# Four mov_lo tiles and two ew tiles in a symmetric-gram graph kernel, and the inverse norms made by a guard and a power on GpSimd

## The chip, the cores and the metric

The kernel runs on one core of a Trainium2 chip. The metric is the time of one execution on the device in microseconds (us); lower is better. Three executions of the kernel before stand behind its time.

## What is computed

For each of 8 graphs (1024 nodes, 128 features) the reference does a pre-normed graph layer with a residual, and then a pre-normed stack of three cosine-weighted convolutions with another residual:

```python
h = jnp.maximum(_layernorm(x), 0.0)
x = x + relu(concat([h, einsum('bid,bij->bjd', h, adj) / degree]) @ W.T + b)   # layer 0
h = jnp.maximum(_layernorm(x), 0.0)
for i in range(3):                                   # the three convolutions
    h = h @ W_i + b_i
    norm = jnp.linalg.norm(h, axis=-1, keepdims=True)
    nh = h / jnp.maximum(norm, 1e-12)
    cos = jnp.einsum('bij,bkj->bik', nh, nh)         # 1024 x 1024, symmetric
    h = jnp.einsum('bpq,bqc->bpc', adj * cos, h)
    (relu after the last)
x = x + h
```

All products are wanted in float32 accuracy. The kernel reaches it by splitting an operand in a high part (fp32r) and a low part (what the high part misses), and adding three products.

## The kernel before

**Phases and slots.** The program is one long list of slots, 256 of them, written out by `Plan`. Eight slots (q = 0 to 7, one for each block of 128 rows) are a phase (f, g): f = 0 is the neighbour sum of layer 0 of graph g, f = 1, 2, 3 are the convolutions. Two graphs go together; after the first two sums the order of phases is (1,a) (1,b) (2,a) (2,b) (0,a') (3,a) (0,b') (3,b), where a', b' are the next two graphs. Each engine runs its own loop over the slots, and does in slot s what is due there, strictly in order; engines wait for each other by semaphores alone.

**What one convolution slot needs**, engine by engine:

- TensorE (PE): in slot s it adds the high products of slot s (`sum_high`, L474), the low products of slot s-1 (`sum_low`, L483, which signals `item_done`), and then makes the gram block of slot s+3 (`cosines`, L445). Half of the symmetric gram comes not from products but from transposes of blocks that VectorE kept in `mirror` (L452). The gram has two buffers: block c+2 waits until block c was read.
- VectorE (DVE): two slots ahead, `times_adj` writes `ew` = gram x rnorm x adjacency (L570), and `times_below` the mirror blocks (L548); then `mirrored_low` writes the part of `mov_lo` that comes from mirrored blocks (L586). That last one waits for the high part of ScalarE and, since `mov_lo` has 3 buffers, for `item_done` of slot s-3.
- ScalarE (ACT): `high_part` rounds to `mov_hi` (L752, L764, L767).
- GpSimd (POOL): `low_part`, one slot ahead, subtracts `mov_hi` from `ew` for the rest of `mov_lo` (L890). `ew` has 3 buffers: `times_adj` of block c waits until POOL has read block c-3.

**Work between phases.** The state of a convolution is made between the slots: `val` (DVE, L692 or L698), its transpose (PE, L501), `ht_hi` (ACT, L839), `ht_lo` (DVE, L706), the squares with their sums `ssum` (ACT, L851), `sta_hi` (ACT, L867) and `sta_lo` (POOL, L902). The inverse norm `rnorm` is needed first by the `ew` of the phase that comes next but one or later. It is made in three steps that are due in successive places: `guard` (DVE, L712: the larger of the sum and 1e-24), `root` (ACT, L778: half the square root), and `nrm` (DVE, `inverse_root`, L617 to L625: reciprocal, a Newton step by a multiplication and a sum, reciprocal). The same `half_root` and `inverse_root` also serve the two layer norms (sets 0 and 1; 16 of their 40 uses). Layer norm statistics are `statistics` (L603 to L611), their results scale `h_sb` and `val` in `normalised` (L785).

Of the kernel before, what the change touches and what calls it, by code (L numbers as in the profile page):

```python
# [5 lines left out]
ALU = mybir.AluOpType  # L6
# [5 lines left out]
P = 128  # L12
NT = 8
HI_AHEAD, LO_AHEAD, COS_AHEAD = 2, 1, 3
RING_HI, RING_LO, RING_EW, RING_ADJ = 3, 3, 3, 4
LN_EPS = 1e-5
NORM_EPS = 1e-12

# [1 line left out]
class Plan:  # L20
# [94 lines left out]
    def spread(self, f, g, s):  # L115
        p = self.pos[f, g]
        last = NT * p - COS_AHEAD - 1
        self.put("tr", (f, g), self.later(s, 2), last)
        self.put("hT_hi", (f, g), self.later(s, 3), last)
        self.put("hT_lo", (f, g), self.later(s, 3), last)  # L120
        self.put("sq", (f, g), self.later(s, 4), last)
        self.put("guard", (f, g), self.later(s, 5), last)
        self.put("root", (f, g), self.later(s, 6), last)
        self.put("nrm", (f, g), self.later(s, 6), last)
        free = NT * (p - 1)
        self.put("sta_hi", (f, g), max(self.later(s, 6), free), NT * p - 1)
        self.put("sta_lo", (f, g), max(self.later(s, 7), free), NT * p - 1)
# [28 lines left out]
def build(nc, x, adj, adj_t, consts, out):  # L156
# [31 lines left out]
    with ctx:  # L188
# [29 lines left out]
        bn6 = [sb(f"bn6_{i}", [P, NT, 6]) for i in range(2)]  # L218
        mean = [sb(f"mean{i}", [P, NT, 3]) for i in range(2)]
        nbias = [sb(f"nbias{i}", [P, NT]) for i in range(2)]  # L220
        ssum = [sb(f"ssum{i}", [P, NT, 2]) for i in range(2)]
        var, rec, half = ([sb(f"{name}{i}", [P, NT]) for i in range(4)] for name in ("var", "rec", "half"))
        pair = [sb(f"pair{i}", [P, NT, 2]) for i in range(4)]
        rstd = [sb(f"rstd{i}", [P, NT]) for i in range(2)]
        rnorm = [sb(f"rnorm{i}", [P, NT]) for i in range(4)]

        w = [cst[:, i * D:(i + 1) * D] for i in range(3)]
# [40 lines left out]
        mean_done = by_set("mean_done", 2)  # L268
        nbias_done = by_set("nbias_done", 2)
        sq_done = sem("sq_done")  # L270
        var_done = by_set("var_done")
        root_done = by_set("root_done")
        rec_done = by_set("rec_done")
        est_done = by_set("est_done")
        half_done = by_set("half_done")
        r_done = by_set("r_done")
        rdeg_done = sem("rdeg_done")

# [264 lines left out]
        def _(dve):  # L543
# [88 lines left out]
                    .then_inc(nbias_done[i], 1)  # L632

            for i in range(2):
                nc.vector.memset(mean[i][:, :, 2:3], LN_EPS)
                nc.vector.memset(ssum[i][:, :, 1:2], NORM_EPS * NORM_EPS).then_inc(eps_set, 1)
            dve.wait_ge(eps_set, 2)
            for s in range(plan.first, plan.end):
                if 0 <= s + HI_AHEAD < SLOTS and is_cos(s + HI_AHEAD):
# [62 lines left out]
                for f, g in plan.due("hT_lo", s):  # L702
                    i, _ = norm_of(f, g)
                    for h, ts, cols in HALVES:
# [1 line left out]
                        nc.vector.tensor_tensor(tiles(ht_lo[i][:, cols]), stage[:, ts, :],  # L706
                                                tiles(ht_hi[i][:, cols]).bitcast(F32), ALU.subtract)\
                            .then_inc(stage_read[h], 1)
                for f, g in plan.due("guard", s):
                    i, n = norm_of(f, g)  # L710
                    dve.wait_ge(sq_done, 2 * plan.nth("sq", (f, g)) + 2)
                    nc.vector.tensor_reduce(var[2 + i][:, :], ssum[i][:, :, :], AX, ALU.max)\  # L712
                        .then_inc(var_done[2 + i], 1)
                for f, g in plan.due("nrm", s):
                    i, n = norm_of(f, g)
                    inverse_root(2 + i, n, rnorm[plan.cos_index[f, g] % 4])

                for h, step in enumerate(["E_bn", "E_bn2"]):
                    for g in plan.due(step, s):
                        statistics(0, plan.nth(step, g), h, x_sb[g % 2], [x_in[g % 2]] * 2, 16 * (g // 2 + 1))  # L720
# [17 lines left out]
        def _(act):  # L738
# [69 lines left out]
            for s in range(plan.first, plan.end):  # L808
                for f, g in plan.due("y", s):
                    p = plan.pos[f, g]  # L810
                    if p > 0:
                        act.wait_ge(stage_full[1], yt_user(p) + 1)
                    for h, _, cols in HALVES:
                        if h == 0:
                            act.wait_ge(y_first, p + 1)
                        else:
                            act.wait_ge(item_done, NT * (p + 1))
                        nc.scalar.activation(yt[:, cols], ysum[:, cols], ACT.Relu if f in (1, 2) else ACT.Copy)\
                            .then_inc(y_read[h], 1)
                if 0 <= s + HI_AHEAD < SLOTS:  # L820
                    high_part(s + HI_AHEAD)

                for g in plan.due("B_root", s):
                    half_root(1, plan.nth("B_bn", g))
                for g in plan.due("B_h", s):
                    i, use = norm_of(1, g)
                    if use > 0:
                        earlier = plan.cos_order[plan.cos_index[1, g] - 2]
                        act.wait_ge(sta_lo_done[1], plan.nth("sta_lo", earlier) + 1)
                    normalised(1, plan.nth("B_nrm", g), val[i], x1_sb[g % 4], second_h)  # L830
                for g in plan.due("B_take", s):
                    take("B_hT", g, ht_user("B_hT", g))
                for f, g in plan.due("hT_hi", s):
                    k = plan.cos_index[f, g]
                    if k >= 2:
                        act.wait_ge(cos_done, NT * (k - 1))
                    for h, ts, cols in HALVES:
                        act.wait_ge(stage_full[h], stage_nth["tr", (f, g)] + 1)
                        nc.scalar.activation(tiles(ht_hi[k % 2][:, cols]), stage[:, ts, :], ACT.Copy)\  # L839
                            .then_inc(ht_hi_done[h], 1)  # L840
                for f, g in plan.due("sq", s):
                    i, n = norm_of(f, g)
                    if n > 0:
                        act.wait_ge(var_done[2 + i], n)
                    act.wait_ge(stage_read[1], made(f, g))
                    for h, ts, _ in HALVES:
                        done = 2 * plan.nth("sq", (f, g)) + h
                        if done > 0:
                            act.wait_ge(sq_done, done)
                        for t in range(NT)[ts]:  # L850
                            a = nc.scalar.activation(squares[:, t % HT, :], val[i][:, t, :], ACT.Square,  # L851
                                                     accum_out=ssum[i][:, t, 0:1])
                        a.then_inc(sq_done, 1)
                for f, g in plan.due("root", s):
                    i, n = norm_of(f, g)
                    half_root(2 + i, n)
                for f, g in plan.due("sta_hi", s):
                    p = plan.pos[f, g]
                    if p > 1:
                        act.wait_ge(item_done, NT * (p - 1))  # L860
                    src = val[norm_of(f, g)[0]] if f else h_sb
                    for h, ts, cols in HALVES:
                        if f:
                            act.wait_ge(stage_read[h], made(f, g))
                        else:
                            act.wait_ge(entry_h[h], plan.nth("E_h", g) + 1)
                        nc.scalar.activation(tiles(sta_hi[p % 2][:, cols]), src[:, ts, :], ACT.Copy)\  # L867
                            .then_inc(sta_hi_done[h], 1)
                for g in plan.due("E_root", s):
                    half_root(0, plan.nth("E_bn", g))  # L870
                for g in plan.due("E_h", s):
                    n = plan.nth("E_h", g)
                    if n > 0:
                        before = min(k for k in range(B) if plan.nth("E_h", k) == n - 1)
                        act.wait_ge(sta_lo_done[1], plan.nth("sta_lo", (0, before)) + 1)
                        act.wait_ge(stage_full[1], stage_nth["E_hT", before] + 1)
                    normalised(0, plan.nth("E_nrm", g), h_sb, x_sb[g % 2], entry_h)
                for g in plan.due("E_take", s):
                    take("E_hT", g, ht_user("E_hT", g))

        @block.gpsimd
        def _(pool):
            def low_part(s):
# [4 lines left out]
                for h, cols in enumerate(parts):  # L888
# [2 lines left out]
                                            mov_hi[:, s % RING_HI, cols].bitcast(F32), ALU.subtract)\  # L891
                        .then_inc(lo_pool, 1)

            for s in range(plan.first, plan.end):
                if 0 <= s + LO_AHEAD < SLOTS and is_cos(s + LO_AHEAD):
                    low_part(s + LO_AHEAD)
                for f, g in plan.due("sta_lo", s):
                    p = plan.pos[f, g]
                    src = val[norm_of(f, g)[0]] if f else h_sb
                    for h, ts, cols in HALVES:  # L900
                        pool.wait_ge(sta_hi_done[h], plan.nth("sta_hi", (f, g)) + 1)
                        nc.gpsimd.tensor_tensor(tiles(sta_lo[p % 2][:, cols]), src[:, ts, :],  # L902
                                                tiles(sta_hi[p % 2][:, cols]).bitcast(F32), ALU.subtract)\
                            .then_inc(sta_lo_done[h], 1)
# [27 lines left out]
```

## Time and profile before

| | |
|---|---|
| median of 3 runs | 902.42 us (898.66 to 908.01) |
| the profiled execution: time, span | 899.22 us, 897.4 us |
| PE busy | 761.6 us, 85% |
| DVE busy | 641.3 us, 71% |
| ACT busy | 521.1 us, 58% |
| POOL busy | 399.9 us, 45% |
| mean granted TensorE clock | 0.961 of full |
| HBM read, written | 71.96 MB, 4.19 MB |
| the chain that ended last | PE 34%, DVE 29%, ACT 15%, issue 9%, DMA 2% |

Busy time is what the profiler saw an engine do; the rest of the span it sat idle. PE's matmuls overlap, so a busy PE is not PE at its peak. "Idle before" is the time for which an engine stood still just before an instruction, with the instruction of another engine whose end released it.

### The profile page before, as it was taken

The numbers are of one execution on the slowest core, as the hardware profiler recorded it, in microseconds if no ns is written. First come the engines' busy times: TensorE is split into PE (matmuls) and PEld (weight loads), VectorE is DVE, ScalarE is ACT, GpSimd is POOL, SyncE is SP. The second block draws the span as 40 slices with busy tenths as digits, with TensorE's granted clock in tenths as the row PEclk, the third lists the DMA queues.
The fourth block names the chain that finished last, engine by engine and source line by source line (L and its number), as shares of the span: only waits on it lengthen the run. The fifth ranks groups of instructions, "written<-read, shape, count | busy, mean of one in ns | idle before, by whom it ended". The sixth has DMA issues, their size and how long they took to land.

```text
span 897.4 us, 12780 instructions
## 1 busy us (share of the span) xinstructions
PE 761.6 (85%) x4000; PEld 620.6 (69%) x4000; DVE 641.3 (71%) x1428; ACT 521.1 (58%) x1273; POOL 399.9 (45%) x308
## 2 busy tenths in 40 slices
PE   4866789888788899978868799998977879999997
PEld 3655677666666677857657678776756667877775
DVE  5757367858767677776967877876785868777775
ACT  6553455656565556666646456656665646556663
POOL 1105166533525356563331646554251345666553
PEclk9989799989999999999999999998999999999999
DMA  8872000005534150001623404000362340000001
GB/s 326 289 280 70 2 1 0 1 1 180 173 97 178 55 164 1 1 1 52 227 98 118 175 21 157 1 1 1 119 210 70 97 186 24 1 1 2 1 1 48
DMA packets 41300, 76.99 MB, mean 86 GB/s; under 512 B 2192, under 2 KB 22672, under 8 KB 41232
## 3 DMA queue, kind: packets, MB, share of 16 engines
q1 hardware_dynamic: 41232, 76.16, 24.9%
q8 instruction: 33, 0.54, 0.3%
q14 instruction: 35, 0.29, 0.1%
HBM read 71.96 MB, written 4.19 MB: 85 GB/s over the span
## 4 chain that ended last, share of the span: by engine, by line
PE 34%; DVE 29%; ACT 15%; issue 9%; DMA 2%; ACTq 0%; DVEq 0%; SPq 0%
PE ysum L474 11%; PE gram L445 8%; DVE ew L570 5%; PE ysum L483 5%; PE stage L499 5%; DVE mov_lo L586 5%; ACT squares L851 4%; DVE val L698 3%; ACT mov_hi L764 3%; PE stage L501 3%; DVE mirror L548 2%; PE gram L452 2%; DVE mov_lo L595 2%; ACT val L785 2%; DVE bn L603 2%
## 5 line engine op out<-in xcount | busy, mean ns | idle before, releaser
L890 POOL TENSOR_TENSOR mov_lo<-ew,mov_hi 128x512 fp32r<-128x512 f32 (+2 forms) x240 | 311.0, 1309 | 424.6 <-ACT mov_hi L767 189.4
L586 DVE SCALAR_TENSOR_TENSOR mov_lo<-gram,rnorm,mov_hi 128x256 fp32r<-128x256 f32 (+1 forms) x144 | 107.9, 749 | 148.3 <-PE ysum L483 77.1
L474 PE MATMUL ysum<-mov_hi,sta_hi 128*128 128x512 f32 x512 | 188.7, 441 | 20.5 <-issue 6.4
L570 DVE SCALAR_TENSOR_TENSOR ew<-gram,rnorm,adjt_sb 128x512 f32<-128x512 f32 (+2 forms) x240 | 173.5, 742 | 24.7 <-PE gram L452 17.8
L474 PE MATMUL ysum<-mov_hi,sta_lo 128*128 128x512 f32 x512 | 171.5, 407 | 0.0
L483 PE MATMUL ysum<-mov_lo,sta_hi 128*128 128x512 f32 x512 | 163.3, 404 | 3.2 <-DVE mov_lo L595 3.2
L764 ACT ACTIVATE mov_hi<-gram,rnorm 128x256 fp32r<-128x256 f32 (+1 forms) x144 | 98.2, 682 | 110.0 <-PE gram L452 48.4
L767 ACT ACTIVATE mov_hi<-ew 128x768 fp32r<-128x768 f32 (+1 forms) x144 | 89.9, 624 | 64.4 <-DVE ew L570 64.3
L483 PEld LDWEIGHTS ysum<-mov_lo,sta_hi 128*128 128x128 f32 x512 | 97.5, 194 | 28.5 <-DVE mov_lo L595 6.7
L474 PEld LDWEIGHTS ysum<-mov_hi,sta_hi 128*128 128x128 f32 x512 | 89.4, 199 | 37.8 <-issue 19.5
L474 PEld LDWEIGHTS ysum<-mov_hi,sta_lo 128*128 128x128 f32 x512 | 100.8, 197 | 20.8
L445 PE MATMUL gram<-ht_hi,ht_lo 128*128 128x512 f32 (+1 forms) x288 | 96.7, 377 | 20.7 <-DVE mov_lo L586 16.2
L452 PE MATMUL gram<-cst,mirror 128*128 128x128 f32 x576 | 89.1, 278 | 24.9 <-DVE mirror L548 24.9
L595 DVE TENSOR_TENSOR mov_lo<-adj_sb,mov_hi 128x1024 fp32r<-128x1024 f32 x64 | 80.2, 1269 | 39.4 <-ACT mov_hi L773 36.5
L548 DVE TENSOR_TENSOR mirror<-gram,adjt_sb 128x768 f32<-128x768 f32 (+1 forms) x144 | 97.9, 680 | 0.0
L452 PEld LDWEIGHTS gram<-cst,mirror 128*128 128x128 f32 x576 | 69.9, 142 | 40.2 <-DVE mirror L548 30.7
L752 ACT ACTIVATE mov_hi<-ew 128x512 fp32r<-128x512 f32 x96 | 57.1, 632 | 68.5 <-DVE ew L570 68.5
L445 PE MATMUL gram<-ht_lo,ht_hi 128*128 128x512 f32 (+1 forms) x288 | 96.3, 362 | 0.0
L445 PE MATMUL gram<-ht_hi 128*128 128x512 f32 (+1 forms) x288 | 91.8, 360 | 0.0
L902 POOL TENSOR_TENSOR sta_lo<-val,sta_hi 128x512 fp32r<-128x512 f32 x48 | 68.7, 1453 | 43.3 <-ACT sta_hi L867 43.0
L445 PEld LDWEIGHTS gram<-ht_hi,ht_lo 128*128 128x128 f32 x288 | 53.2, 193 | 48.0 <-DVE mov_lo L586 28.7
L773 ACT ACTIVATE mov_hi<-adj_sb 128x1024 fp32r<-128x1024 f32 x64 | 67.3, 1055 | 28.6 <-DMA adj_sb<-in_adj 14.9
(49 smaller groups left out, 903.0 us busy)
## 6 DMA issues: line engine op xcount, KB each, us to landing
adj_sb<-in_adj SPq DMA_DIRECT2D x64, 512.0 KB, 4.5
adjt_sb<-in_adj_t SPq DMA_DIRECT2D x8, 1024.0 KB, 5.0
adjt_sb<-in_adj SPq DMA_DIRECT2D x8, 768.0 KB, 6.7
adjt_sb<-in_adj_t SPq DMA_DIRECT2D x8, 768.0 KB, 5.9
x_sb<-in_x SPq DMA_DIRECT2D x8, 512.0 KB, 6.6
adjt_sb<-in_adj SPq DMA_DIRECT2D x8, 512.0 KB, 6.9
adjt_sb<-in_adj_t SPq DMA_DIRECT2D x8, 512.0 KB, 3.6
out<-x_sb SPq DMA_DIRECT2D x8, 512.0 KB, 3.6
```

The source lines that it names most:

```text
L445: mm = nc.tensor.matmul(gram[:, c % 2, part], sta[:, cols], mov[:, part], start=(sta is lo), stop=(sta is hi and mov is hi))
L452: mm = nc.tensor.transpose(gram[:, c % 2, p * P:(p + 1) * P], mirror[:, b * P:(b + 1) * P], ident)
L474: mm = nc.tensor.matmul(ysum[:, part], sta[:, q * P:(q + 1) * P], mov_hi[:, s % RING_HI, part], start=(q == 0 and sta is hi), stop=False)
L483: mm = nc.tensor.matmul(ysum[:, part], sta_hi[p % 2][:, q * P:(q + 1) * P], mov_lo[:, s % RING_LO, part], start=False, stop=(q == NT - 1))
L548: nc.vector.tensor_tensor(mirror_row(q), src.rearrange("p (r c) -> p r c", r=2), times(g, q)[1].rearrange("p (r c) -> p r c", r=2), ALU.mult)\
L570: nc.vector.scalar_tensor_tensor(out=ew[:, c % RING_EW, cols], in0=gram[:, c % 2, cols], scalar=rnorm[plan.cos_index[f, g] % 4][:, q:q + 1 ...
L586: nc.vector.scalar_tensor_tensor(out=mov_lo[:, s % RING_LO, part], in0=gram[:, c % 2, part], scalar=rnorm[plan.cos_index[f, g] % 4][:, q:q ...
L595: nc.vector.tensor_tensor(mov_lo[:, s % RING_LO, :], adj_tile(s), mov_hi[:, s % RING_HI, :].bitcast(F32), ALU.subtract).then_inc(lo_dve, 1)
L764: nc.scalar.activation(mov_hi[:, s % RING_HI, :start], gram[:, c % 2, :start], ACT.Copy, scale=rnorm[plan.cos_index[f, g] % 4][:, q:q + 1] ...
L767: nc.scalar.activation(mov_hi[:, s % RING_HI, start:], ew[:, c % RING_EW, start:], ACT.Copy)\
L890: nc.gpsimd.tensor_tensor(mov_lo[:, s % RING_LO, cols], ew[:, c % RING_EW, cols], mov_hi[:, s % RING_HI, cols].bitcast(F32), ALU.subtract)\
L902: nc.gpsimd.tensor_tensor(tiles(sta_lo[p % 2][:, cols]), src[:, ts, :], tiles(sta_hi[p % 2][:, cols]).bitcast(F32), ALU.subtract)\
```

## The change

Three edits. The ring of `mov_lo` gets 4 buffers and that of `ew` 2 (the same memory in all). The three steps of the inverse norm become two instructions on GpSimd, at the place `nrm` in the plan: a maximum with 1e-24 (`guarded`) and a power of -0.5 (`rnorm`). The helper tiles and semaphores of sets 2 and 3 go.

```diff
-RING_HI, RING_LO, RING_EW, RING_ADJ = 3, 3, 3, 4
+RING_HI, RING_LO, RING_EW, RING_ADJ = 3, 4, 2, 4
...
-        self.put("guard", (f, g), self.later(s, 5), last)
-        self.put("root", (f, g), self.later(s, 6), last)
         self.put("nrm", (f, g), self.later(s, 6), last)
...
         @block.vector
...
-                for f, g in plan.due("guard", s):
-                    i, n = norm_of(f, g)
-                    dve.wait_ge(sq_done, 2 * plan.nth("sq", (f, g)) + 2)
-                    nc.vector.tensor_reduce(var[2 + i][:, :], ssum[i][:, :, :], AX, ALU.max)\
-                        .then_inc(var_done[2 + i], 1)
-                for f, g in plan.due("nrm", s):
-                    i, n = norm_of(f, g)
-                    inverse_root(2 + i, n, rnorm[plan.cos_index[f, g] % 4])
...
         @block.scalar
...
                     if n > 0:
-                        act.wait_ge(var_done[2 + i], n)
+                        act.wait_ge(r_done[2 + i], n)
...
-                for f, g in plan.due("root", s):
-                    i, n = norm_of(f, g)
-                    half_root(2 + i, n)
...
         @block.gpsimd
...
+            nc.gpsimd.memset(power[:, :], -0.5).then_inc(power_set, 1)
+            pool.wait_ge(power_set, 1)
             for s in range(plan.first, plan.end):
+                for f, g in plan.due("nrm", s):
+
+                    i, n = norm_of(f, g)
+                    pool.wait_ge(sq_done, 2 * plan.nth("sq", (f, g)) + 2)
+                    nc.gpsimd.tensor_scalar(guarded[:, :], ssum[i][:, :], NORM_EPS * NORM_EPS, None, ALU.max)\
+                        .then_inc(guard_done, 1)
+                    pool.wait_ge(guard_done, plan.cos_index[f, g] + 1)
+                    nc.gpsimd.tensor_tensor(rnorm[plan.cos_index[f, g] % 4][:, :], guarded[:, :], power[:, :],
+                                            ALU.pow).then_inc(r_done[2 + i], 1)
                 if 0 <= s + LO_AHEAD < SLOTS and is_cos(s + LO_AHEAD):
                     low_part(s + LO_AHEAD)
```

How the instructions stand, at the place where the norm of (2,2) is made, in phase (1,3). On GpSimd, before, the six instructions of slots q = 2 to 7 (`sta_lo` between them):

```order
L890 TENSOR_TENSOR mov_lo<-ew,mov_hi 128x768 [waits hi_done,item_done] x2
L890 TENSOR_TENSOR mov_lo<-ew,mov_hi 128x512 [waits hi_done,item_done] x2
L890 TENSOR_TENSOR mov_lo<-ew,mov_hi 128x256 [waits hi_done,item_done]
L902 TENSOR_TENSOR sta_lo<-val,sta_hi 128x512 [waits sta_hi_done_h0]
L902 TENSOR_TENSOR sta_lo<-val,sta_hi 128x512 [waits sta_hi_done_h1]
L890 TENSOR_TENSOR mov_lo<-ew,mov_hi 128x256 [waits hi_done,item_done]
```

And of the change, the same stretch:

```order
L878 TENSOR_TENSOR mov_lo<-ew,mov_hi 128x768 [waits hi_done,item_done] x2
L878 TENSOR_TENSOR mov_lo<-ew,mov_hi 128x512 [waits hi_done,item_done]
L889 TENSOR_SCALAR guarded<-ssum 128x8 [waits sq_done]
L892 TENSOR_TENSOR rnorm<-guarded,power 128x8 [waits guard_done]
L878 TENSOR_TENSOR mov_lo<-ew,mov_hi 128x512 [waits hi_done,item_done]
L878 TENSOR_TENSOR mov_lo<-ew,mov_hi 128x256 [waits hi_done,item_done]
```

The two new instructions stand between the `mov_lo` parts of q = 4 and q = 5, so those of q = 5 and later are queued behind `sq_done`, the end of ScalarE's squares.

On VectorE, before, from the `mov_lo` part of q = 5 to the `ew` of q = 6 in the phase before it, (1,2), where the norm of (1,3) is made (there one slot earlier than in the other phases):

```order
L586 SCALAR_TENSOR_TENSOR mov_lo<-gram,rnorm,mov_hi 128x512 [waits item_done,hi_done]
L712 TENSOR_REDUCE var<-ssum 128x8 [waits sq_done]
L617 RECIPROCAL rec<-pair 128x8 [waits root_done3]
L619 SCALAR_TENSOR_TENSOR pair<-rec,var 128x8 [waits rec_done3]
L623 TENSOR_REDUCE half<-pair 128x8 [waits est_done3]
L625 RECIPROCAL rnorm<-half 128x8 [waits half_done3]
L570 SCALAR_TENSOR_TENSOR ew<-gram,rnorm,adjt_sb 128x256 [waits lo_pool,cos_done,adjt_in0_3]
```

And of the change:

```order
L587 SCALAR_TENSOR_TENSOR mov_lo<-gram,rnorm,mov_hi 128x512 [waits item_done,hi_done]
L571 SCALAR_TENSOR_TENSOR ew<-gram,rnorm,adjt_sb 128x256 [waits lo_pool,cos_done,adjt_in0_3]
```

Five instructions are gone between one `mov_lo` part and the next `ew`. The `ew` still waits for `lo_pool`, but that wait is now for the block two before it, not three.

## Rows read from the trace of the kernel before

**Rows 1.** The page, part 1: busy time, share of the span, instructions

```profile
PE 761.6 (85%) x4000; PEld 620.6 (69%) x4000; DVE 641.3 (71%) x1428; ACT 521.1 (58%) x1273; POOL 399.9 (45%) x308
```

**Rows 2.** Windows: phases (1,3), (3,2); length, busy PE PEld DVE ACT POOL, clock, DMA

```profile
338.40:363.20 24.80, 23.90 (x135) 19.87 (x133) 18.82 (x37) 15.24 (x40) 15.00 (x13) 1.00 0.00 1
...
441.60:474.80 33.20, 26.04 (x152) 22.27 (x153) 20.95 (x59) 20.68 (x44) 12.63 (x10) 0.95 0.39 136
```

**Rows 3.** Waits: who waited for whom, us in total, times, longest

```profile
DVE mov_lo L586 <- PE ysum L483: 77.1, 46, 2.8
```

**Rows 4.** Timeline, DVE, end of phase (1,3): start, duration, line, operation, idle before

```profile
353.95 1.02 DVE L586 SCALAR_TENSOR_TENSOR mov_lo<-gram,rnorm,mov_hi 128x768 fp32r<-128x768 f32 x1 [1.55 <-ACT mov_hi L764]
354.89 0.16 DVE L712 TENSOR_REDUCE var<-ssum 128x8 f32<-128x16 f32 x1
...
356.09 0.45 DVE L570 SCALAR_TENSOR_TENSOR ew<-gram,rnorm,adjt_sb 128x256 f32<-128x256 f32 x1
357.58 1.02 DVE L586 SCALAR_TENSOR_TENSOR mov_lo<-gram,rnorm,mov_hi 128x768 fp32r<-128x768 f32 x1 [1.05 <-ACT mov_hi L764]
```

**Rows 5.** Timeline, PE, the same stretch

```profile
355.02 0.50 PE L445 MATMUL gram<-ht_hi,ht_lo 128*128 128x512 f32 x1 [0.28 <-DVE mov_lo L586]
...
358.66 0.73 PE L445 MATMUL gram<-ht_hi,ht_lo 128*128 128x512 f32 x2 [0.62 <-DVE mov_lo L586]
```

**Rows 6.** Timeline, the same stretch: the last square (ACT), and POOL's part of q = 5

```profile
352.94 0.19 ACT L851 ACTIVATION_READ_ACCUMULATOR squares<-val 128x1 f32 x1
...
350.04 1.29 POOL L890 TENSOR_TENSOR mov_lo<-ew,mov_hi 128x512 fp32r<-128x512 f32 x1 [0.57 <-PE ysum L483]
```

**Rows 7.** Lines, kept apart by form: busy, mean ns of one (POOL, 256 columns)

```profile
L890 POOL TENSOR_TENSOR mov_lo<-ew,mov_hi 128x256 fp32r<-128x256 f32 x48 | 35.2, 733 | 129.9 <-ACT mov_hi L767 103.4 <-PE ysum L483 26.5
```

**Rows 8.** Timeline, phase (3,2), q = 4 to 7: DVE

```profile
455.50 0.75 DVE L586 SCALAR_TENSOR_TENSOR mov_lo<-gram,rnorm,mov_hi 128x512 fp32r<-128x512 f32 x1 [2.53 <-PE ysum L483]
...
464.02 1.02 DVE L586 SCALAR_TENSOR_TENSOR mov_lo<-gram,rnorm,mov_hi 128x768 fp32r<-128x768 f32 x1 [2.75 <-PE ysum L483]
```

**Rows 9.** Timeline, the same stretch: PE

```profile
459.87 0.88 PE L452 MATMUL gram<-cst,mirror 128*128 128x128 f32 x6 [1.61 <-DVE mirror L548]
...
467.88 0.63 PE L501 MATMUL stage<-cst,val 128*128 128x128 f32 x4 [1.55 <-ACT val L785]
469.42 0.63 PE L501 MATMUL stage<-cst,val 128*128 128x128 f32 x4 [0.91 <-ACT val L785]
```

**Rows 10.** Timeline, end of phase (2,3): DVE, then PE

```profile
412.72 1.02 DVE L586 SCALAR_TENSOR_TENSOR mov_lo<-gram,rnorm,mov_hi 128x768 fp32r<-128x768 f32 x1 [2.61 <-PE ysum L483]
...
417.56 0.81 PE L474 MATMUL ysum<-mov_hi,sta_hi 128*128 128x512 f32 x2 [1.17 <-ACT mov_hi L764]
```

**Rows 11.** Timeline, end of phase (0,5): DVE, then PE

```profile
494.46 1.02 DVE L619 SCALAR_TENSOR_TENSOR pair<-rec,var 128x8 f32<-128x8 f32 x1
...
496.80 0.44 PE L452 MATMUL gram<-cst,mirror 128*128 128x128 f32 x2 [1.12 <-DVE mirror L548]
```

**Rows 12.** Timeline, phase (1,3), q = 3: DVE's three instructions, POOL's of q = 1 and 2, PE

```profile
340.92 1.02 DVE L570 SCALAR_TENSOR_TENSOR ew<-gram,rnorm,adjt_sb 128x768 f32<-128x768 f32 x1
341.85 0.68 DVE L548 TENSOR_TENSOR mirror<-gram,adjt_sb 128x512 f32<-128x512 f32 x1
344.17 0.48 DVE L586 SCALAR_TENSOR_TENSOR mov_lo<-gram,rnorm,mov_hi 128x256 fp32r<-128x256 f32 x1 [1.63 <-PE ysum L483]
...
339.42 4.33 POOL L890 TENSOR_TENSOR mov_lo<-ew,mov_hi 128x512 fp32r<-128x512 f32 x3 [0.93 <-ACT mov_hi L752]
...
344.59 0.60 PE L452 MATMUL gram<-cst,mirror 128*128 128x128 f32 x4
```

**Rows 13.** Timeline, phase (1,0), the norm of (1,1): DVE, PE, DVE

```profile
107.20 0.17 DVE L712 TENSOR_REDUCE var<-ssum 128x8 f32<-128x16 f32 x1 [1.78 <-ACT squares L851]
...
107.56 0.61 PE L483 MATMUL ysum<-mov_lo,sta_hi 128*128 128x512 f32 x2
...
108.41 0.46 DVE L570 SCALAR_TENSOR_TENSOR ew<-gram,rnorm,adjt_sb 128x256 f32<-128x256 f32 x1
```

More of the change, by code:

```diff
@@ L220, in build @@
         nbias = [sb(f"nbias{i}", [P, NT]) for i in range(2)]
-        ssum = [sb(f"ssum{i}", [P, NT, 2]) for i in range(2)]
-        var, rec, half = ([sb(f"{name}{i}", [P, NT]) for i in range(4)] for name in ("var", "rec", "half"))
-        pair = [sb(f"pair{i}", [P, NT, 2]) for i in range(4)]
+        ssum = [sb(f"ssum{i}", [P, NT]) for i in range(2)]
+        var, rec, half = ([sb(f"{name}{i}", [P, NT]) for i in range(2)] for name in ("var", "rec", "half"))
+        pair = [sb(f"pair{i}", [P, NT, 2]) for i in range(2)]
         rstd = [sb(f"rstd{i}", [P, NT]) for i in range(2)]
+        guarded, power = sb("guarded", [P, NT]), sb("power", [P, NT])
         rnorm = [sb(f"rnorm{i}", [P, NT]) for i in range(4)]
@@ L270, in build @@
         sq_done = sem("sq_done")
[L271 to L275, printed above, removed]
+        var_done = by_set("var_done", 2)
+        root_done = by_set("root_done", 2)
+        rec_done = by_set("rec_done", 2)
+        est_done = by_set("est_done", 2)
+        half_done = by_set("half_done", 2)
+        guard_done = sem("guard_done")
+        power_set = sem("power_set")
         r_done = by_set("r_done")
@@ L634, in _ @@
             for i in range(2):
-                nc.vector.memset(mean[i][:, :, 2:3], LN_EPS)
-                nc.vector.memset(ssum[i][:, :, 1:2], NORM_EPS * NORM_EPS).then_inc(eps_set, 1)
+                nc.vector.memset(mean[i][:, :, 2:3], LN_EPS).then_inc(eps_set, 1)
             dve.wait_ge(eps_set, 2)
@@ L851, in _ @@
                             a = nc.scalar.activation(squares[:, t % HT, :], val[i][:, t, :], ACT.Square,
-                                                     accum_out=ssum[i][:, t, 0:1])
+                                                     accum_out=ssum[i][:, t:t + 1])
                         a.then_inc(sq_done, 1)
-                for f, g in plan.due("root", s):
-                    i, n = norm_of(f, g)
-                    half_root(2 + i, n)
                 for f, g in plan.due("sta_hi", s):
```

## The prediction

> **What bounds the kernel now.** I read the page's busy shares first: PE is busy for 761.6 of 897.4 us, DVE for 641.3 [rows 1]. So at most 136 us can be won without taking work from PE, and this change takes none: the matmuls of all slots stay. Then windows, one for each phase. A plain phase, as (1,3), lasts 24.80 us with 23.90 of PE: nearly full. The phases in which the next graphs are prepared beside it are not: (3,2) has 33.20 us with 26.04 of PE [rows 2]. The question for each edit is therefore whether a gap of PE ends with it. For that I followed the chain back from PE's gaps in one round of eight phases (313 to 530 us); rounds repeat three times, with short plain phases at both ends.
>
> In the plain phase the chain is: the squares end (ACT, 352.94 + 0.19 = 353.13), then `mov_hi` and the `mov_lo` part of q = 6 (DVE, 353.95 to 354.97), then the guard and the inverse root, and only at 356.09 the `ew` of q = 7, then its `mov_lo` part at 357.58 to 358.60 [rows 4, 6]. PE waits for these two `mov_lo` parts, 0.28 and 0.62 us [rows 5]. The norm itself isn't wanted there at all; it only stands ahead of `ew` in DVE's order.
>
> DVE's largest wait is on the ring of `mov_lo`: 77.1 us in 46 waits for PE's low products [rows 3]. Most of it has cover, since DVE has nothing urgent behind it. It has none in (3,2): DVE stands still for 2.53 us ahead of 455.50, what follows it (layer norm statistics, `ew`, `mirror`) comes late, and PE waits 1.61 us for the mirror; DVE stands still again for 2.75 us ahead of 464.02, the layer norm's scale comes late, and PE waits 1.55 and 0.91 us for `val` [rows 8, 9].
>
> **The change, part by part.**
>
> *Norm off DVE and ACT.* In the plain phase 356.09 - 354.97 = 1.12 us leave DVE's order ahead of the `ew` of q = 7 [rows 4]. There are 24 norms; 13 stand at such a place (one due beside q = 3 or 4 of a phase whose end PE waits for).
>
> *Norm onto POOL.* Two instructions and two hand-overs now stand after `sq_done` and ahead of POOL's part of q = 5. That part ran at 350.04 to 351.33, while the squares ended at 353.13 [rows 6]: it comes some 4 us later. Who waits for it: PE's low products of q = 5 (at 357.42, not soon enough to matter), and, because `ew` has only two buffers now, the `ew` of q = 7. If X is the time from the end of the squares to the start of POOL's part, hand-overs included, that part ends at 353.13 + X + 1.29 and `ew` can start 0.1 later, at 354.52 + X. It starts at 356.09 today. So the gain at this place is 1.57 - X, at most 1.12; it is nothing at X = 1.57, and a loss above it. X isn't in the trace. From below: both instructions as cheap as POOL's slope makes them. 256 columns take 0.733 us and 512 take 1.29 [rows 6, 7], thus 2.2 ns a column and 0.18 us fixed, so 8 columns make 0.2 us; twice that and 0.2 us of hand-overs give X = 0.6. From above: a power as a program of a hundred such passes over 8 columns would be 0.18 + 100 x 8 x 2.2 ns = 1.9 us, X = 2.3. I take 0.6 us for the power, as 8 columns are little whatever is done to them, and X = 1.1: then `ew` starts at 355.6, 0.5 earlier. The chain behind it (PE's gap of 0.62) gets these 0.5; the gap of 0.28 hangs on the squares, which come up to 0.4 earlier since `val` no longer queues behind a `mov_lo` part that waits for its ring. Together 0.8 of the 0.9 us: 13 x 0.8 = 10.
>
> *Ring of four, in the round's full phases.* In (3,2) the `mov_lo` parts no longer wait at 455.50 and 464.02. The mirror comes about 2.2 us earlier, more than PE's 1.61; the second move brings the scale forward too, and of 1.55 + 0.91 about 1.8 goes: 3.4. In (2,3) DVE waits 2.61 us ahead of 412.72, and behind it stand the norm and, through `ew`, PE's gap of 1.17 [rows 10]: ring and norm together take all of it, 1.2. In (0,5) one instruction of the norm alone takes 1.02 us and PE waits 1.12 for the mirror behind it [rows 11]: 1.1. In (3,3) I count 1.4, by the same two kinds of place. Sum 7.1 for a round, 21 for three.
>
> *Ring of two.* At q = 3 of nine phases the `ew` begins before POOL is done with the block two before it: at 340.92, where POOL's part of q = 1 ends at 339.42 + 2 x 1.29 = 342.0 [rows 12]. So `ew` comes 1.15 us later and the mirror behind it ends at 342.1 + 1.0 + 0.7 = 343.8. PE wants it at 344.59 [rows 12]: 0.8 us of cover, cost nothing. The `mov_lo` part behind it waited until 344.17 anyway. If PE came a microsecond sooner the cover would be gone, at 9 x 1.15 = 10 us. At q = 2 it is 0.1, covered too.
>
> *One bad place.* The norm of (1,1), in the start-up: the squares end only at 107.2, PE wants the low products of q = 5 at 107.56 and DVE the `ew` of q = 7 at 108.41 [rows 13], while POOL's part of q = 5 is now queued until 107.2 + 1.1 + 1.3 = 109.6. Cost 1.2 to 2: I take 2.
>
> Sum: 10 + 21 - 2 = 29. PE's gaps are followed by others of another origin (the wait for `h_sb`, DMA, the sums' own DVE work), and part of what one gives is taken by the next; I take 24. Against the profiled execution's own 899.2 us (span 897.4 and 1.8 around it) that is 875. The median of the runs shown, 902.4, lies 3.2 above that execution, so the predicted time is 878.
>
> A page's rule speaks against the move. The Trainium skill, GPSIMD Engine Reference, section 2.1 (Instruction dispatch), says that the first call of a newly loaded GpSimd program pays about 6 us, with no instruction in the profile that shows it. No run here shows it. Were it so once, at the first norm, the sum would be about 5 us less; it is no part of the sum above.
>
> **The rivals.**
>
> *A slow power.* Place: the 13 norms, through POOL's part of q = 5 and the ring of two to the `ew` of q = 7. For it: nothing in the trace bounds a power on POOL, and POOL's slope is about twice DVE's. Against: only 8 columns. Price: each us of X above 1.57 is 13 us. The edit breaks even with the rest at about X = 2.7 (13 x 1.1 + 2 against 80% of 21). At X = 4.3, 13 x 2.7 + 2 = 37 against 17 gives 922 on the scale of the median: slower.
>
> *The gaps move and stay.* The ring only moves DVE's waits from PE's low products to the gram and to ACT, and PE's gaps in the full phases are set by DVE's total work (20.95 of 33.20 us [rows 2]) and ACT's. For it: the waits come in rows, one after another. Against: the chains of rows 8 and 9 have no other holder within 1.6 us. Time: 895 to 903, no change.
>
> *The ring of two bites.* The cover at q = 3 is only 0.8 us. Time: 878 + 10 = 888, still faster.
>
> *GpSimd's program is fetched anew at each change of operation.* It is a mechanism of POOL: every norm would hold all of POOL's parts behind it, and each us of it costs as in the first rival. With 6 us more at each of 13 places it is 878 + 13 x 6 = 956, slower. For it nothing in the trace (POOL runs one operation throughout). By the Trainium skill, GPSIMD Engine Reference, section 2.1, such a fetch is paid at the first call alone.
>
> **How the numbers follow.** Forecast 0.60 (its own range 866 to 892), gaps that stay 0.17, slow power 0.14, ring of two 0.05, fetches 0.04. The range goes from 864 (all 29 us and the gains before them, 3 more) to 908, which leaves out most of the slow power and the fetches. About 1%, 9 us, is what a measurement of this kernel can tell from no change. Faster: the forecast, the ring of two and a little of the second, 0.66. Same: 0.16. Slower: 0.18.
>
> **What would show it.** The time of the power and of X in POOL's rows: right if X is 0.6 to 1.6. The `ew` of q = 7 in plain phases at 1.5 to 2.5 us after the last square, and plain phases of about 24.0 us. No wait of `mov_lo` on PE in (3,2), and PE's gap for the mirror gone there. The wait of `ew` for POOL at q = 3, about 1.1 us nine times, with no gap of PE behind it. Wrong if POOL's waits for `sq_done` show up as gaps of PE, or if PE's idle time in (3,x) stays at 4 us or more.

## The result, and the profile after

| | before | after |
|---|---|---|
| median | 901.12 us (4 runs) | 871.29 us (4 runs, 870.72 to 873.13) |
| ratio to before | | 0.9661, 95% interval 0.9604 to 0.9717 |
| profiled execution's span | 897.4 us | 869.5 us |

The change is 3.4% faster, 30 us. The forecast was 878. The page after, parts 1 and 4, to be laid beside [rows 1]:

```profile
PE 751.7 (86%) x4000; PEld 619.8 (71%) x4000; DVE 620.4 (71%) x1306; ACT 516.5 (59%) x1249; POOL 441.4 (51%) x357
...
DVE 27%; PE 26%; ACT 15%; issue 12%; POOL 7%; DMA 2%; ACTq 0%; DVEq 0%; SPq 0%; POOLq 0%
```

PE's 4000 instructions take 10 us less although none was taken away, and POOL, which had no share of the chain that ended last, has 7% of it.

The power itself, in the view of the tile `rnorm` on POOL (operation, count, shortest, median and longest in ns), and the waits of the whole span (who waited for whom: us, times, longest):

```profile
L892 POOL TENSOR_TENSOR rnorm<-guarded,power x24: 1665/1666/1675, 61.4 to 833.8; 128x8 f32<-128x8 f32 x24
```

```profile
POOL guarded L889 <- ACT squares L842: 156.6, 21, 33.6
...
DVE mov_lo L587 <- ACT mov_hi L755: 86.6, 59, 3.7
...
DVE ew L571 <- POOL mov_lo L878: 56.4, 47, 5.2
```

The power takes 1.67 us for 8 columns, more than POOL takes for 512 columns of a subtraction. The 77.1 us of `mov_lo` on PE's low products [rows 3] are gone from the list; in their place stand 56.4 us of `ew` on POOL, which before was no entry at all.

The windows of phases (1,3), (3,2) and (0,5), for [rows 2] (length, busy PE, PEld, DVE, ACT, POOL, clock, DMA share, GB/s):

```profile
328.30:353.20 24.90, 23.75 (x135) 19.88 (x133) 18.21 (x32) 15.16 (x39) 16.82 (x15) 1.00 0.00 1
...
430.60:460.20 29.60, 25.73 (x152) 22.28 (x153) 20.00 (x55) 20.50 (x43) 14.14 (x11) 0.94 0.45 152
460.20:480.80 20.60, 17.78 (x88) 13.82 (x86) 17.27 (x25) 13.27 (x38) 7.65 (x6) 1.00 0.34 115
```

(3,2) fell from 33.20 to 29.60 us; the plain phase (1,3) did not move. Phase lengths from the start of one phase's first high product to the next one's:

| phase | before | after | forecast of the difference |
|---|---|---|---|
| (1,3), plain | 24.81 | 24.88 | -0.8 |
| (2,3) | 31.03 | 29.94 | -1.2 |
| (3,2) | 33.16 | 29.65 | -3.4 |
| (0,5) | 22.21 | 20.59 | -1.1 |
| (3,3) | 32.47 | 31.13 | -1.4 |

The last four give 7.6 us in this round, forecast 7.1. In the rounds before and after it they give 10.1 and 10.6: (3,0) and (3,4) had lasted 34.26 and 34.71 us and are 29.58 and 29.60 now, and (2,1) and (2,5) fell by 2.6 and 2.3 us where (2,3) fell by 1.1. These twelve full phases hold all of the gain, 28 us. The 13 plain phases from (1,1) to (3,6) together stay within 0.1 us, and the start-up phases (0,0) and (1,0) changed by -1.5 and +0.9.

Part of such differences is TensorE's granted clock, which moves from phase to phase. In (2,3) it was 0.95 before and is 0.89 now, and PE's busy time went from 25.00 to 25.58 us, so its idle time fell by 1.7 us for the 1.1 that the length shows. In (3,4) it was 0.90 and is 0.94. In (0,0) it was 0.92 and is 1.00, and that phase is as short, 20.07 us at 1.00, in a run further below whose only edit is the ring of `ew`; its 1.5 us are not put down to the change.

**Why the plain phase kept its length.** Timeline of POOL, then DVE, then PE at the end of phase (1,3), for [rows 4, 5, 6] (start, duration, operation, idle before and its releaser):

```profile
337.58 1.29 POOL L878 TENSOR_TENSOR mov_lo<-ew,mov_hi 128x512 fp32r<-128x512 f32 x1 [1.33 <-ACT mov_hi L758]
342.61 0.24 POOL L889 TENSOR_SCALAR guarded<-ssum 128x8 f32<-128x8 f32 x1 [3.74 <-ACT squares L842]
342.94 1.67 POOL L892 TENSOR_TENSOR rnorm<-guarded,power 128x8 f32<-128x8 f32 x1
344.57 2.00 POOL L878 TENSOR_TENSOR mov_lo<-ew,mov_hi 128x512 fp32r<-128x512 f32 x2
...
342.34 0.19 ACT L842 ACTIVATION_READ_ACCUMULATOR squares<-val 128x1 f32 x1
...
343.35 1.02 DVE L587 SCALAR_TENSOR_TENSOR mov_lo<-gram,rnorm,mov_hi 128x768 fp32r<-128x768 f32 x1 [1.91 <-ACT mov_hi L755]
345.97 0.48 DVE L571 SCALAR_TENSOR_TENSOR ew<-gram,rnorm,adjt_sb 128x256 f32<-128x256 f32 x1 [1.61 <-POOL mov_lo L878]
347.51 1.02 DVE L587 SCALAR_TENSOR_TENSOR mov_lo<-gram,rnorm,mov_hi 128x768 fp32r<-128x768 f32 x1 [1.05 <-ACT mov_hi L755]
...
348.58 0.73 PE L446 MATMUL gram<-ht_hi,ht_lo 128*128 128x512 f32 x2 [1.15 <-DVE mov_lo L587]
```

The last square ends at 342.53, POOL's part of q = 5 starts at 344.57: X is 2.04 us, forecast 1.1. The `ew` of q = 7 starts at 342.53 + 2.04 + 1.29 + 0.11 = 345.97, after 1.61 us of waiting for POOL, and PE stands still for 1.15 us behind it where it had 0.28 and 0.62. The five instructions that left DVE are replaced by a wait of more than their length.

**Where the gain is.** Timeline of DVE and PE in phase (3,2), for [rows 8, 9]:

```profile
441.70 0.74 DVE L587 SCALAR_TENSOR_TENSOR mov_lo<-gram,rnorm,mov_hi 128x512 fp32r<-128x512 f32 x1
...
449.44 1.02 DVE L587 SCALAR_TENSOR_TENSOR mov_lo<-gram,rnorm,mov_hi 128x768 fp32r<-128x768 f32 x1 [1.05 <-ACT mov_hi L755]
...
447.05 0.82 PE L453 MATMUL gram<-cst,mirror 128*128 128x128 f32 x6
...
454.83 0.63 PE L502 MATMUL stage<-cst,val 128*128 128x128 f32 x4 [0.91 <-ACT val L776]
```

The 2.53 us of DVE ahead of its first `mov_lo` part are gone, so is PE's gap of 1.61 for the mirror, and of 1.55 + 0.91 for `val` only 0.91 is left.

### The profile page after: what moved, and what is told of

The parts are those of the page before. It is cut to its first block, busy times and chain, and to the rows that moved or that the text cites. A ratio compares the mean times of both kernels' runs of the same rounds, so it can differ in the third digit from the quotient of the medians.

```text
span 869.5 us, 12683 instructions
## 1 busy us (share of the span) xinstructions
PE 751.7 (86%) x4000; PEld 619.8 (71%) x4000; DVE 620.4 (71%) x1306; ACT 516.5 (59%) x1249; POOL 441.4 (51%) x357
## 4 chain that ended last, share of the span: by engine, by line
DVE 27%; PE 26%; ACT 15%; issue 12%; POOL 7%; DMA 2%; ACTq 0%; DVEq 0%; SPq 0%; POOLq 0%
DVE ew L571 8%; PE ysum L475 8%; PE gram L446 6%; POOL mov_lo L878 5%; PE ysum L484 4%; ACT mov_hi L755 3%; DVE mirror L549 3%; ACT squares L842 3%; PE stage L502 3%; DVE val L698 3%; PE gram L453 2%; PE stage L500 2%; ACT val L776 2%; ACT h_sb L776 2%; DVE mov_lo L587 2%
## 5 line engine op out<-in xcount | busy, mean ns | idle before, releaser
L571 DVE SCALAR_TENSOR_TENSOR ew<-gram,rnorm,adjt_sb 128x512 f32<-128x512 f32 (+2 forms) x240 | 174.7, 746 | 89.1 <-POOL mov_lo L878 56.4
L475 PE MATMUL ysum<-mov_hi,sta_hi 128*128 128x512 f32 x512 | 186.8, 437 | 17.4 <-issue 6.4
L484 PE MATMUL ysum<-mov_lo,sta_hi 128*128 128x512 f32 x512 | 161.1, 398 | 4.8 <-POOL mov_lo L878 2.6
L889 POOL TENSOR_SCALAR guarded<-ssum 128x8 f32<-128x8 f32 x24 | 5.8, 240 | 156.6 <-ACT squares L842 156.6
```

What stands on the lines that cost most here:

```text
L475: mm = nc.tensor.matmul(ysum[:, part], sta[:, q * P:(q + 1) * P], mov_hi[:, s % RING_HI, part], start=(q == 0 and sta is hi), stop=False)
L484: mm = nc.tensor.matmul(ysum[:, part], sta_hi[p % 2][:, q * P:(q + 1) * P], mov_lo[:, s % RING_LO, part], start=False, stop=(q == NT - 1))
L571: nc.vector.scalar_tensor_tensor(out=ew[:, c % RING_EW, cols], in0=gram[:, c % 2, cols], scalar=rnorm[plan.cos_index[f, g] % 4][:, q:q + 1 ...
```

## The experiments

Each is compared with the kernel before on the same chip (medians of 900.7 and 901.3 us on the two that were used). The theory: the rings carry the gain of the full phases; in the plain phases the early place of the norm in POOL's order, its length and the ring of two for `ew` together eat what leaves DVE.

**The rings alone** (`e1_rings`): the kernel before with

```diff
-RING_HI, RING_LO, RING_EW, RING_ADJ = 3, 3, 3, 4
+RING_HI, RING_LO, RING_EW, RING_ADJ = 3, 4, 2, 4
```

> The kernel before with the rings alone (mov_lo 4, ew 2); the norm stays on VectorE and ScalarE. My theory: the rings carry the gain of the full phases (3,a) (33.2 to about 29.8 us) and little elsewhere: (0,b) and (2,b) keep their norm gaps (1.1 us each), plain phases fall by the 0.4 us that the squares come earlier, to 24.4. Sum about 19 us less than before, 882. Rival (the norm's move carries the gain, the ring only moves waits): within 4 us of before, 897 to 902.

Measured: 870.8 us, ratio 0.9663 (0.9643 to 0.9682), the same as the whole change. (3,2) lasts 29.50 us, (1,3) 24.40, (0,5) 22.00:

```profile
327.30:351.70 24.40, 23.80 (x135) 19.88 (x133) 18.92 (x37) 15.38 (x40) 15.08 (x13) 1.00 0.00 1
...
429.30:458.80 29.50, 25.52 (x153) 22.17 (x153) 20.93 (x59) 20.71 (x44) 12.65 (x10) 0.94 0.45 154
458.80:480.80 22.00, 18.12 (x86) 13.68 (x86) 17.94 (x29) 13.84 (x39) 6.80 (x4) 1.00 0.31 106
```

All three phases as expected; the sum was expected 11 us too small. Phases that the expectation took to change little gave the rest: the three (2,b) 4.7 us, the three (3,b) 2.8 and (1,0) 2.9. So the rings are worth 30 us, and the move of the norm on top of them is worth nothing: it shortens (0,5) by 1.4 us, lengthens the plain phase by 0.5 and (1,0) by 3.7 (47.33 us for 43.60).

**The norm alone** (`e2_norm`): the changed kernel with the rings of before.

```diff
-RING_HI, RING_LO, RING_EW, RING_ADJ = 3, 4, 2, 4
+RING_HI, RING_LO, RING_EW, RING_ADJ = 3, 3, 3, 4
```

> The norm alone on GpSimd, rings 3 and 3 as before. My theory: with three ew buffers the ew of q = 7 does not wait for the delayed GpSimd part of q = 5, so the 1.67 us power costs nothing there, and plain phases lose the 0.62 us gap (24.8 to about 24.2); (0,b) and (2,b) lose about 1.1 us each; (3,a) stays at 33 us. Sum about 13 us less, 888. Rival (the power's length costs by itself, whatever the ring): no gain in plain phases, 24.8 or more, sum 895 or more.

Measured: 875.4 us, ratio 0.9715 (0.9695 to 0.9734); again more than expected. Its windows of (1,3) and (3,2), and DVE's wait of `ew` for POOL:

```profile
328.60:352.50 23.90, 23.66 (x135) 19.96 (x133) 18.03 (x32) 15.04 (x39) 16.53 (x14) 1.00 0.01 1
...
428.50:463.20 34.70, 27.79 (x153) 23.35 (x153) 19.93 (x55) 20.53 (x43) 14.18 (x11) 0.90 0.37 130
```

```profile
DVE ew L571 <- POOL mov_lo L878: 0.2, 1, 0.2
```

With three `ew` buffers the plain phases are shorter than before although the power takes 1.67 us: 23.90 us, and the wait for POOL is 0.2 us in the whole span. The rival that the length costs whatever the ring falls. The full phases (3,a) keep most of their length: (3,2) lasts 34.70 us, longer than before at a clock of 0.90 for 0.95, and (3,0) and (3,4) last 31.77 and 33.06; none comes near the 29.6 of the changed kernel. Four `mov_lo` buffers are what they need.

**The ring of two alone** (`e6_ew2`): the kernel before with `RING_EW` 2 and `RING_LO` 3.

> The kernel before with the ring of ew at 2 and nothing else changed (mov_lo stays at 3). My theory: the waits for GpSimd at q = 3 (about 1.1 us, nine places) have cover, so the time stays within 2 us of before. Rival (the ring of two bites by itself): 9 x 1.1 = 10 us slower, about 911.

Measured: 898.96 us, ratio 0.9986 (0.9961 to 1.001). DVE now waits 21.3 us for POOL in 24 places,

```profile
DVE ew L570 <- POOL mov_lo L890: 21.3, 24, 1.3
```

and the time does not change: the cover that [rows 12] showed is there. The cover holds for more than was forecast: ten waits of 1.06 to 1.35 us, where nine of 1.15 were counted, and ten more of about 0.7 us. The ring of two is harmless by itself.

**The norm behind the urgent part** (`e4_late`): the changed kernel with POOL's order turned round in a slot.

```diff
             for s in range(plan.first, plan.end):
+                if 0 <= s + LO_AHEAD < SLOTS and is_cos(s + LO_AHEAD):
+                    low_part(s + LO_AHEAD)
                 for f, g in plan.due("nrm", s):
...
-                if 0 <= s + LO_AHEAD < SLOTS and is_cos(s + LO_AHEAD):
-                    low_part(s + LO_AHEAD)
```

> The changed kernel with the two GpSimd instructions behind the mov_lo part of the same slot instead of ahead of it. My theory: the mov_lo part of q = 5 no longer waits for the squares, the ew of q = 7 no longer waits for it, and the gap of 1.15 us in each plain phase (24.88) goes to near nothing: plain phases 23.8, in sum 10 to 15 us less than the changed kernel's 871, so 856 to 861. Rival (PE's gap in plain phases is set by the squares and ScalarE, not by GpSimd's order): 868 to 872, plain phases stay at 24.8.

Measured: 845.05 us, ratio 0.9381 (0.9357 to 0.9405), 26 us below the change, more than expected, and the fastest of the kernels here that compute the whole. POOL's timeline and the window of (1,3):

```profile
328.88 1.30 POOL L878 TENSOR_TENSOR mov_lo<-ew,mov_hi 128x512 fp32r<-128x512 f32 x1 [0.36 <-ACT mov_hi L758]
332.27 0.24 POOL L891 TENSOR_SCALAR guarded<-ssum 128x8 f32<-128x8 f32 x1 [2.09 <-ACT squares L842]
332.59 1.67 POOL L894 TENSOR_TENSOR rnorm<-guarded,power 128x8 f32<-128x8 f32 x1
```

```profile
317.90:341.40 23.50, 23.50 (x136) 20.01 (x134) 18.12 (x32) 15.23 (x39) 17.09 (x14) 1.00 0.01 1
```

The part of q = 5 ends at 330.2, ahead of the squares, and PE is busy for all of the 23.50 us. The squares weren't what held the plain phase; POOL's order was. Of the 26 us, the 13 plain phases give 19, and (1,0) gives 5.8 (41.54 us for 47.33), which the expectation had left out.

**The same with the rings of before** (`e8_late33`): the diff of the late order and that of the norm alone together.

> The two GpSimd instructions behind the mov_lo part, with the rings 3 and 3 of before. Against the norm alone ahead of it (875.4) it tells whether the order matters without the ring of two. My theory: little, 0 to 3 us less, since with three ew buffers nothing urgent waits for that part: 872 to 876. Rival (the late order carries the gain by itself): 855 or less.

Measured: 872.12 us, ratio 0.9665 (0.963 to 0.9701): 3 us less than with the early order, as expected, though the two intervals just touch, so this may be less. So the order matters by 26 us beside a ring of two and by at most a few beside a ring of three. Medians of the four:

| | rings 3 and 3 | rings 4 and 2 |
|---|---|---|
| norm early | 875.4 | 871.3 |
| norm late | 872.1 | 845.1 |

With the norm late the two parts nearly add up (rings alone -30, norm alone -29, together -56); with the norm early they don't (-30 and -25, together -30).

**A cheap instruction in the power's place** (`e7_cheap`): it leaves the square root out, so its inverse norms are not the reference's.

```diff
-            nc.gpsimd.memset(power[:, :], -0.5).then_inc(power_set, 1)
+            nc.gpsimd.memset(power[:, :], 0.001).then_inc(power_set, 1)
...
-                                            ALU.pow).then_inc(r_done[2 + i], 1)
+                                            ALU.mult).then_inc(r_done[2 + i], 1)
```

> The changed kernel with a multiplication by 0.001 in place of the power on the same 8 columns, so the inverse norms are wrong; all else stands where it stood. It gives the norm the size that I had predicted (about 0.2 us in place of 1.67). My theory: X falls from 2.04 to about 0.6, plain phases from 24.88 to 23.7, in sum 12 to 17 us less than the changed kernel: 855 to 859. Rival (the length of the power costs nothing in the changed kernel, the place in the order alone does): 868 or more, as GpSimd's part still comes only after the squares.

Measured: 843.76 us, ratio 0.9366 (0.9333 to 0.9398), 27.5 us below the change, again more than expected. The multiplication, and the place in phase (1,3):

```profile
L892 POOL TENSOR_TENSOR rnorm<-guarded,power x24: 201/202/205, 61.1 to 807.3; 128x8 f32<-128x8 f32 x24
```

```profile
333.98 0.23 POOL L889 TENSOR_SCALAR guarded<-ssum 128x8 f32<-128x8 f32 x1 [3.75 <-ACT squares L842]
334.30 0.20 POOL L892 TENSOR_TENSOR rnorm<-guarded,power 128x8 f32<-128x8 f32 x1
334.46 1.99 POOL L878 TENSOR_TENSOR mov_lo<-ew,mov_hi 128x512 fp32r<-128x512 f32 x2
```

X is about 0.6 us, and plain phases such as (1,3) last 23.4 to 23.5 us, as with the late order. In these phases the size of the power decides whether the early order costs anything, and the rival that the place alone does falls. In (1,0) the place still costs with the cheap instruction: 45.01 us for 41.54 in the late order. The total is as low as the late order's largely because (3,2) and (3,4) ran at a granted clock of 1.00 here, 28.71 and 28.73 us, and at 0.89 and 0.94 there, 30.90 and 29.68. Why the clock differed, and whether the other values that this kernel computes have a part in it, no run shows.

**The power twice** (`e5_power2`), in the early order:

```diff
+                    nc.gpsimd.tensor_tensor(spare[:, :], guarded[:, :], power[:, :], ALU.pow)
                     nc.gpsimd.tensor_tensor(rnorm[plan.cos_index[f, g] % 4][:, :], guarded[:, :], power[:, :],
```

> The changed kernel with the power done twice for each norm (the first result goes to a spare tile), so 1.67 us more on GpSimd ahead of the mov_lo part of q = 5. My theory, by the formula 1.57 - X for each of 13 places: 13 x 1.67 = 22 us more than the changed kernel, about 893, plain phases 26.5. Rival (cover is left at these places): less than 8 us more, 871 to 879.

Measured: 921.46 us, ratio 1.0225 (1.0208 to 1.0242): 50 us more than the change, more than twice what the formula gave. The rival of the cover falls, but the sum by the formula is short too. PE at the end of phase (1,3), the window of the phase, and then both for phase (2,7):

```profile
363.95 0.51 PE L484 MATMUL ysum<-mov_lo,sta_hi 128*128 128x512 f32 x1 [0.32 <-POOL mov_lo L878]
366.61 1.22 PE L446 MATMUL gram<-ht_hi,ht_lo 128*128 128x512 f32 x2 [2.15 <-DVE mov_lo L587]
367.63 1.05 PE L446 MATMUL gram<-ht_lo,ht_hi 128*128 128x512 f32 x2
...
369.33 0.90 PE L475 MATMUL ysum<-mov_hi,sta_hi 128*128 128x512 f32 x2
370.07 0.63 PE L475 MATMUL ysum<-mov_hi,sta_lo 128*128 128x512 f32 x2
```

```profile
344.70:372.70 28.00, 25.52 (x135) 21.02 (x133) 18.31 (x32) 15.15 (x39) 18.63 (x15) 0.94 0.00 1
```

```profile
859.77 0.50 PE L484 MATMUL ysum<-mov_lo,sta_hi 128*128 128x512 f32 x1 [0.30 <-POOL mov_lo L878]
862.42 0.73 PE L446 MATMUL gram<-ht_hi,ht_lo 128*128 128x512 f32 x2 [2.15 <-DVE mov_lo L587]
862.99 0.63 PE L446 MATMUL gram<-ht_lo,ht_hi 128*128 128x512 f32 x2
...
840.50:867.00 26.50, 24.05 (x135) 19.89 (x133) 18.15 (x32) 15.16 (x39) 18.31 (x15) 1.00 0.00 1
```

PE's gap grew by 1 us only (2.15 for 1.15), but behind it the pairs of matmuls last 1.05 us where they take 0.62: the granted clock of the phase is 0.94 where it was 1.00. The phase lasts 28.0 us for 24.9. Phase (2,7) tells the two costs apart: it has nearly the same two gaps, but its clock stays at 1.00 and its pairs at 0.63 us, and it lasts 26.46 us for 24.86. That is 1.6 us more, what the formula gives, and the other plain phases pay some 1.5 us of clock on top.

**The power twice in the late order** (`e9_late_power2`): both diffs together.

> The late order with rings 4 and 2 (845.1) and the power done twice. My theory: once the power stands behind the urgent part its length has cover: 0 to 4 us more, 845 to 849. Rival (GpSimd is now the bound, and each added us at 24 places is paid): 24 x 1.67 = 40 us more, 885.

Measured: 852.18 us, ratio 0.9449 (0.942 to 0.9479), 7 us above the late order, where the early order paid 50 for the same instruction. The plain phase is still full:

```profile
321.70:345.10 23.40, 23.40 (x135) 19.95 (x133) 18.21 (x32) 15.15 (x39) 18.10 (x16) 1.00 0.01 1
```

In the profiled executions 2.4 us of the 7 are in the start-up phase (0,1), 38.08 us for 35.68, 1.3 in (1,0), 5.1 in the three phases (3,b) and 1.7 in (1,2), (1,4) and (1,6); other phases, (3,2) above all, are some 3 us shorter. POOL is not the bound.

## Why the prediction was right and where it was wrong

The time, 871.3, lies 7 us below the forecast of 878, in the likeliest case's own range. That the sum came so close is partly luck, as errors of opposite sign met in it. It was 10 us for the plain phases, 21 for the full ones, 2 off for the start-up and 5 off because gaps follow gaps; the traces have nothing, 28, 1 off in (1,0), none of the 5, and 1.5 in (0,0) that no term had. Of the signs named beforehand, three of the plain phase did not come: X is 2.04 and not 0.6 to 1.6, the `ew` of q = 7 starts 3.4 us behind the last square and not 1.5 to 2.5, and the phase lasts 24.9 us and not 24.0.

- **Ring of four in the full phases: right.** Forecast 7.1 us a round, 7.6 in the round that was read. The two waits of (3,2) went, as did the mirror's gap. In all three rounds it is 28 us for the 21 forecast, and the 5 us taken off because gaps follow gaps were not called for. This term held the norm's share too: with the rings alone these phases give 19.6 us, and what the norm adds is mostly in the three (0,b), 5.1 us.
- **Norm off DVE and onto POOL: the mechanism was right, its term was mis-sized.** The formula (gain 1.57 - X, through POOL's part of q = 5 and the ring of two) describes what happened: the `ew` starts 0.11 after that part ends, and it starts 3.44 us behind the last square, 0.5 us later than before. But the power was put at 0.6 us "as 8 columns are little whatever is done to them", and takes 1.67, close to the upper bound of 1.9 that stood beside it. X is 2.04, so the 13 x 0.8 = 10 us came out at about nothing. With the multiplication in its place they were there.
- **Slow power: the rival was half true.** X = 2.04 lies beyond 1.57 and short of the break-even at 2.7. The doubled power, X = 3.7, is the rival itself, and it is slower than before, 921; the prediction had 922 at X = 4.3. The price of 13 us for one us of X was too low, 50 for 1.67 between these two kernels: it had the wait, as (2,7) shows, and not the clock.
- **Ring of two at q = 3: right.** The wait is there and covered; alone it changes nothing. What the prediction didn't weigh as a choice is that the ring of two is also what lets the late part reach `ew` at q = 7. It had that in the formula, but as a given.
- **The bad place, where the norm of (1,1) is made: right in place, too small.** In phase (1,0) PE waits 2.60 us for POOL's part of q = 5 and 2.16 for the `mov_lo` part ahead of the gram; the phase lasts 47.33 us for 46.48. The rings alone had made it 43.60, so the norm costs 3.7 us there for the 2 that were taken.

```profile
106.59 0.50 PE L484 MATMUL ysum<-mov_lo,sta_hi 128*128 128x512 f32 x1 [2.60 <-POOL mov_lo L878]
109.25 1.22 PE L446 MATMUL gram<-ht_hi,ht_lo 128*128 128x512 f32 x2 [2.16 <-DVE mov_lo L587]
```

- **Gaps that move and stay: this rival falls.** PE's gaps of [rows 9] went with DVE's waits of [rows 8], and the phase became as much shorter.
- **A fetch of GpSimd's program: not seen.** The first norm of the program runs with no delay ahead of it (the last square ends at 60.96, the guard starts at 61.04) and its power takes as long as all others:

```profile
61.04 0.24 POOL L889 TENSOR_SCALAR guarded<-ssum 128x8 f32<-128x8 f32 x1 [33.59 <-ACT squares L842]
61.36 1.67 POOL L892 TENSOR_TENSOR rnorm<-guarded,power 128x8 f32<-128x8 f32 x1
```

The Trainium skill, GPSIMD Engine Reference, section 2.1 (Instruction dispatch), has about 6 us for the first call of a newly loaded program; here the two hand-overs ahead of two operations that the kernel had not used before take 0.08 us each, so the trace shows no such time. Whether they were resident from the start no run here shows.

## What to carry to other kernels

An instruction that is moved to an idle engine is paid for by what is queued behind it, not by that engine's load: ask what stands behind the wait that it brings, and put it behind whatever is ready earlier. Here that choice was worth 26 us, nearly as much as the whole change. When a ring gets shorter, go again through all producers of that ring that another edit delays: the ring of two and the early norm were each harmless or nearly so, and the early norm beside the ring of two costs 26 us against the late one.

## What was not expected of the hardware

- **A power on GpSimd takes 1.67 us on 128 x 8**, against 0.20 for a multiplication and 0.24 for a maximum with a constant on the same columns, the first two alike within 10 ns each time. By the two instructions' difference of 1.47 us a column costs about 0.18 us more than with a multiplication, if it grows with columns; no run here had another size.
- **A gap of PE costs more than its idle time.** Plain phases with 0.9 us of gaps last 24.8 us, and without any 23.4: 1.4 us. The rest is in busy time, 23.90 [rows 2] against 23.42 in the late order; the first pair behind a gap lasts 0.73 us [rows 5] where a pair takes 0.62, which is about 0.1 us for each gap, and where the rest arises is not shown. For the late order this explains some 4 us of the 11 to 16 by which the expectation was too small; 5.8 more are those of phase (1,0).
- **A longer gap costs clock too, though not each time.** In the doubled power's phase (1,3) the gaps of 0.32 and 2.15 us are followed by pairs of 1.05 us for 0.62, and the phase's granted clock is 0.94: for part of it the clock is at the level of 1.2 GHz and not 2.4. So it is in 11 of the 12 plain phases from (2,0) on; in the twelfth, (2,7), gaps of 0.30 and 2.15 us leave it at 1.00. With the single gap of 1.15 us in the changed kernel it stays at 1.00. The Trainium skill, TensorE: Matmul & The Clock Gate, Part 1, has the array's clock halved when the engine has been too idle for a while; the trace of (1,3) agrees, with pairs 1.7 times as long.
- **Small DVE instructions with two SBUF inputs wait for POOL's subtraction to end, but not for its power.** The multiplication of two 128 x 8 tiles takes 0.17 us elsewhere and 1.02 us in [rows 11], while POOL is in two instructions that take 3.27 us in place of 2.6:

```profile
493.42 3.27 POOL L890 TENSOR_TENSOR mov_lo<-ew,mov_hi 128x512 fp32r<-128x512 f32 x2 [13.01 <-ACT mov_hi L752]
```

  In the kernel before, 12 of the 40 multiplications take longer than 0.17 us, from 0.39 to 1.85. All 12 start while POOL is in a `mov_lo` part, and end 0.02 us behind the end of that part or, in one case, of the next. The 28 others start while POOL is in no instruction:

```profile
L619 DVE SCALAR_TENSOR_TENSOR pair<-rec,var x40: 167/168/1850, 8.3 to 864.7; 128x8 f32<-128x8 f32 x40
```

  In the changed kernel three small multiplications of the layer norm (`nbias`) run inside a power on POOL, and each takes 0.17 us; three others beside a `mov_lo` part take 1.32. By the Trainium skill, GPSIMD Engine Reference, section 1 (Specifications), the two engines share SBUF interfaces and get in each other's way when a VectorE instruction has two SBUF inputs. The trace agrees for the subtraction, and beside the power it shows no such delay. The multiplication in [rows 11] belongs to the norm, so this wait is part of what the norm's move takes from (0,5).
